# Attention, two layernorms and an int8 layer on one core: start loads in long rows, one bias copy, a ring of four, and new instruction orders

**Profiler page.** The page is one execution under the profiler, slowest core; times in us unless marked ns, Lnnn a source line. Parts: engine busy times, 40 slices in busy tenths (PEclk is TensorE's granted clock), DMA queues, the critical chain, the costliest instruction groups (busy, mean ns, idle before and its releaser), DMA issues.

```text
span 163.5 us, 4893 instructions
## 1 busy us (share of the span) xinstructions
PE 137.1 (84%) x1699; PEld 90.9 (56%) x1704; DVE 136.2 (83%) x335; ACT 124.5 (76%) x244; POOL 92.8 (57%) x204
## 2 busy tenths in 40 slices
PE   7879129999999999899999999999999898893220
PEld 6254026675576576767657867667677455462000
DVE  3579306889898999899999999999999898699893
ACT  3563206899889999899999999999999897893000
POOL 1188600761177863174269996985957822084892
PEclk9999955999999999999999999999999997799555
DMA  4897701000000101000010000102012001000035
GB/s 155 295 381 111 215 19 28 2 8 0 2 6 12 28 18 24 14 4 2 8 26 14 16 6 18 22 8 76 4 24 65 18 4 66 0 6 0 0 128 193
DMA packets 11017, 8.28 MB, mean 51 GB/s; under 512 B 6385, under 2 KB 9842, under 8 KB 10994
## 3 DMA queue, kind: packets, MB, share of 16 engines
q1 hardware_dynamic: 10706, 7.54, 16.3%
q10 hardware_dynamic: 288, 0.43, 0.8%
HBM read 4.69 MB, written 2.10 MB: 42 GB/s over the span
## 4 chain that ended last, share of the span: by engine, by line
PE 73%; DVE 13%; ACT 5%; issue 3%; SPq 3%; DMA 1%; POOLq 0%; POOL 0%; ACTq 0%; DVEq 0%
PE front_ps L790 19%; PE score_ps L730 12%; PE score_ps L727 9%; PE mix_ps L748 8%; PE side_ps L771 5%; PE side_ps L756 3%; ACT prob L487 3%; DVE nmax L606 3%; PE dense_ps L829 3%; PE front_ps L791 3%; SPq L363 2%; PE side_ps L759 2%; DVE stat L560 2%; PE dense_ps L814 2%; PE mix_ps L707 2%
## 5 line engine op out<-in xcount | busy, mean ns | idle before, releaser
L606 DVE TENSOR_REDUCE nmax<-front_ps 128x1 f32<-128x320 f32 (+21 forms) x137 | 87.9, 676 | 15.7 <-PE front_ps L791 14.2
L487 ACT ACTIVATE prob<-score_ps 128x512 bf16<-128x512 f32 x160 | 89.4, 601 | 13.4 <-PE score_ps L727 8.4
L790 PE MATMUL front_ps<-qkA 128*128 128x384 bf16 (+9 forms) x171 | 51.9, 334 | 1.1 <-DVE nmax L606 0.5
L730 PE MATMUL score_ps<-qkA 128*128 128x512 bf16 x96 | 36.1, 389 | 1.9 <-ACT prob L487 1.7
L791 PE MATMUL front_ps<-tab 128*128 128x32 bf16 (+2 forms) x176 | 32.4, 186 | 0.4
L748 PE MATMUL mix_ps<-qkv,prob 128*128 128x17 bf16 x640 | 32.1, 171 | 0.6 <-ACT prob L487 0.4
L748 PEld LDWEIGHTS mix_ps<-qkv,prob 128*128 128x128 bf16 x640 | 27.0, 96 | 7.4 <-ACT prob L487 1.0
L727 PE MATMUL score_ps<-qkA,kD 128*128 128x128 bf16 x256 | 24.8, 222 | 7.0 <-DMA qkA<-peakT 6.5
L790 PEld LDWEIGHTS front_ps<-qkA 128*128 128x128 bf16 x176 | 17.1, 97 | 11.1 <-issue 4.9
L727 PEld LDWEIGHTS score_ps<-qkA,kD 128*128 128x128 bf16 x256 | 15.4, 98 | 11.1 <-DMA qkA<-peakT 6.7
L416 POOL TENSOR_TENSOR rot<-qkv,tab 128x320 bf16<-128x320 bf16 x14 | 10.4, 745 | 18.1 <-ACT qkv L493 11.3
(11 more groups left out here) (73 smaller groups left out, 188.3 us busy)
## 6 DMA issues: line engine op xcount, KB each, us to landing
out<-fo SPq DMA_DIRECT2D x7, 256.0 KB, 2.2
kD<-in_own SPq DMA_DIRECT2D x3, 512.0 KB, 7.7
kD<-qkA SPq DMA_DIRECT2D x64, 16.0 KB, 1.9
xt<-in_xT SPq DMA_DIRECT2D x1, 768.0 KB, 7.0
qkA<-peakT SPq DMA_DIRECT2D x32, 4.0 KB
xt<-in_xT SPq DMA_DIRECT2D x2, 128.0 KB, 3.4
bfc<-in_bias SPq DMA_DIRECT2D x2, 128.0 KB, 9.8
out<-fo SPq DMA_DIRECT2D x2, 128.0 KB, 2.0
```

Source lines behind the costliest of these rows:

```text
L487: act.activation(prob[:, u % PROB_RING, :].rearrange("p (h t c) -> p t h c", h=GH, c=SUB), score_ps[u % SCORE_RING][:, :].rearrange("p (t ...
L606: dve.tensor_reduce(to, src, AX.X, ALU.max, negate=True).then_inc(max_ok, 1)
L730: mm = pe.matmul(score_ps[u % SCORE_RING][:, :].rearrange("p (t c) -> p t c", c=TOK), qkA[:, n, GH + g, TOK * j:TOK * (j + 1)], qkA[:, n, ...
L790: pe.matmul(bank, queries, qkA[:, n, GH + g:GH + g + fit, 0:wide], start=True, stop=False)
```

**Timings so far.**

- median of three executions: 163.32 us (163.1 to 164.58)
- profiled execution: 165.38 us, span 163.5 us
- PE busy (matmuls): 137.1 us, 84%
- DVE busy: 136.2 us, 83%
- ACT busy: 124.5 us, 76%
- POOL busy: 92.8 us, 57%
- TensorE clock, mean granted: 0.93 of full speed
- read from HBM / written: 4.69 MB / 2.10 MB

**Reference program.**

```python
q, k, v = x @ Wq + bq, x @ Wk + bk, x @ Wv + bv          # 16 / 4 / 4 heads of 16
q, k = q * cos + rotate_half(q) * sin, k * cos + rotate_half(k) * sin
attn = where(causal, q @ k.T * 16 ** -0.5, finfo.min)     # each key head serves 4 query heads
a = (softmax(attn) @ v) @ Wo
x1 = layernorm(x + a)                                     # x is the "residual" here
scale = max(absmax(x1), 1e-7) / 127                       # one per token
q8 = int8(clip(round(x1 / scale), -128, 127))
ffn = float16((q8 @ weight.T) * scale * w_scale + bias)   # weight is int8, 256 x 256
y = layernorm(x1 + ffn)                                   # fp32, 4 x 512 x 256
```

**Modification.** It has four parts.

1. On the host, `Wo`, the int8 weight and the residual are laid out so that each of the 128 partitions is one contiguous row: `wo` 128 x 512 bf16 (1 KB), `w8` 128 x 512 int8 (512 B), `xres` 128 x 4096 bf16 (8 KB). The loads read these rows.
2. The order of the loads: the third part of `xt` ahead of the second and third `own` (as it was), then `w8`, `wo`, `xres`, and the two broadcasts `wsc` and `bfc` last. The bias is loaded once and broadcast over the two tiles of a group by the access pattern. `w8` has a semaphore of its own, and step `w` waits for that alone, not for four loads.
3. The copied sums `mixs` and the reciprocals `rden` get a ring of four slots where two were.
4. The table `ORDER` has new lists for all five engines.

The branches for `DMA_TURNS = ()` and `POOL_SCALE = False` are not taken; `wait_turned`, `wait_unroped` and `wait_roped` then give the waits that stood there before.

```diff
-            for n in range(OWN_RING if FOLD else 0):
+            if FOLD:
+                sp.dma_start(kD[:, 0, :, :, :].rearrange("p g t c -> p (g t c)"), own).then_inc(own_in[0], 16)
+            sp.dma_start(xt[:, :, SEQ:], xT[:, :, SEQ:]).then_inc(xt_in[2], 16)
+            for n in range(1, OWN_RING if FOLD else 0):
                 sp.dma_start(kD[:, n, :, :, :].rearrange("p g t c -> p (g t c)"), own).then_inc(own_in[n], 16)
-                if n == 0:
-                    sp.dma_start(xt[:, :, SEQ:], xT[:, :, SEQ:]).then_inc(xt_in[2], 16)
-            sp.dma_start(wo[:, :, :], Wo.rearrange("(c p) d -> p c d", p=128)).then_inc(wo_in, 16)
-            sp.dma_start(w8[:, :, :], wT.rearrange("(c p) d -> p c d", p=128)).then_inc(dense_in, 16)
+            sp.dma_start(w8[:, :, :].rearrange("p c d -> p (c d)"), wT).then_inc(w8_in, 16)
+            sp.dma_start(wo[:, :, :].rearrange("p c d -> p (c d)"), Wo).then_inc(wo_in, 16)
+            sp.dma_start(xres[:, :, :].rearrange("p s d -> p (s d)"), x).then_inc(xres_in, 16)
             sp.dma_start(wsc[:, :], w_scale.rearrange("d a -> a d").broadcast_to([128, HID])).then_inc(dense_in, 16)
-            for m in range(2):
-                sp.dma_start(bfc[:, m, :], bias.rearrange("(a d) -> a d", a=1).broadcast_to([128, HID])).then_inc(dense_in, 16)
-            sp.dma_start(xres[:, :, :], x.rearrange("(s p) d -> p s d", p=128)).then_inc(xres_in, 16)
+            sp.dma_start(bfc[:, :], bias.rearrange("(a d) -> a d", a=1).broadcast_to([128, HID])).then_inc(dense_in, 16)
...
                 elif kind == "w":
-                    pool.wait_ge(dense_in, 16 * 4)
+                    pool.wait_ge(w8_in, 16)
...
-                    need(act, att_ok, u - 1)
-                    act.activation(mixs[:, u % 2, :], mix_ps[:, 0:HEADS * VA], ACT.Copy).then_inc(mixed_ok, 1)
+                    need(act, att_ok, u + 1 - SUMS_RING)
+                    act.activation(mixs[:, u % SUMS_RING, :], mix_ps[:, 0:HEADS * VA], ACT.Copy).then_inc(mixed_ok, 1)
...
     "sync": """
-        k0 g0 k1 k2 g1 g2 g3 g4 k3 k4 g5 k5 k6 k7 g6 g7 g8 k8 k9 g9 k10 g10 k11 k12 g11 k13 O0 g12 g13 k14 k15 O1 g14 g15 O2
+        k0 g0 k1 g1 g2 k2 k3 g3 g4 k4 k5 g5 g6 k6 k7 g7 k8 g8 g9 k9 k10 g10 k11 g11 g12 k12 g13 k13 k14 g14 O0 k15 O1 g15 O2
         O3 O4 O5 O6 O7 O8
...
+    arrays["wT"] = np.ascontiguousarray(arrays["wT"].reshape(KC, 128, -1).transpose(1, 0, 2)).reshape(128, -1)
+    arrays["Wo"] = np.ascontiguousarray(arrays["Wo"].reshape(KC, 128, HID).transpose(1, 0, 2)).reshape(128, -1)
+    arrays["x"] = np.ascontiguousarray(arrays["x"].reshape(ALL, 128, HID).transpose(1, 0, 2)).reshape(128, -1)
```

More of the change, by code:

```diff
@@ L46 @@
 FOLD = True
+DMA_TURNS = ()
+POOL_SCALE = False
 OWN_RING = 3
@@ L329, in ropes_before, with wait_turned, wait_unroped, wait_roped @@
             return sum((v in DVE_ROPES) == own for v in range(u))
+        def wait_turned(eng, u):
+            if u in DMA_TURNS:
+                eng.wait_ge(turned_in[u % 2], 16 * (SUBS + 1) * sum(v % 2 == u % 2 for v in DMA_TURNS if v <= u))
+            else:
+                eng.wait_ge(side_free, side_at("T", u) + 1)
+        def wait_unroped(eng, u):
+            if u in DMA_TURNS:
+                wait_turned(eng, u)
+            else:
+                eng.wait_ge(side_full, side_at("T", u) + 1)
+        def wait_roped(eng, u):
+            if u in DVE_ROPES:
+                eng.wait_ge(ropedv_ok, 2 * (ropes_before(u, True) + 1))
+            else:
+                eng.wait_ge(roped_ok, 2 * (ropes_before(u, False) + 1))
         slow_tiles = sum(len(DENSE[p]) for p in range(len(DENSE)) if p not in FAST)
@@ L365, in _ @@
                             .then_inc(own_in[u % OWN_RING], 16)
+                elif kind == "T":
+                    n, i = u // TILES, u % TILES
+                    sp.wait_ge(roped_set, 6 if FOLD else 4)
+                    wait_roped(sp, u)
+                    sp.dma_start_transpose(out=qkA[:, n, GH:, TOK * i:TOK * (i + 1)], in_=roped[:, u % 2, GH * TOK:BLOCKS * TOK])\
+                        .then_inc(turned_in[u % 2], 16)
+                    for t in range(SUBS):
+                        sp.dma_start_transpose(out=qkA[:, n, t, TOK * i:TOK * (i + 1)].rearrange("p (h c) -> p h c", c=SUB),
+                                               in_=roped[SUB * t:SUB * (t + 1), u % 2, 0:GH * TOK])\
+                            .then_inc(turned_in[u % 2], 16)
                 elif kind == "g":
@@ L463, in _ @@
                         pool.wait_ge(fw_ok, done)
[L464 removed]
+                    pool.tensor_tensor(f16[:, two, :], fo[:, part, :], bfc[:, :].unsqueeze(1).broadcast_to([128, len(ms), HID]), ALU.add).then_inc(f16_ok, len(ms))
                     pool.wait_ge(f16_ok, done)
@@ L643, in _ @@
                                       apply_absolute_value=True).then_inc(amax_ok, len(ms))
-                    dve.wait_ge(amax_ok, done)
-                    dve.tensor_scalar(qsc[:, part], amax[:, part], Q_EPS, 1.0 / 127.0, ALU.max, ALU.mult).then_inc(qsc_ok, len(ms))
-                    dve.wait_ge(qsc_ok, done)
-                    if LINEAR_ACT and u not in FAST:
-                        dve.tensor_copy(qscf[:, part], qsc[:, part])
-                    dve.reciprocal(qrec[:, part], qsc[:, part]).then_inc(qrec_ok, len(ms))
+                    if u in FAST or not POOL_SCALE:
+                        before = slow_tiles if POOL_SCALE else 0
+                        dve.wait_ge(amax_ok, done)
+                        dve.tensor_scalar(qsc[:, part], amax[:, part], Q_EPS, 1.0 / 127.0, ALU.max, ALU.mult)\
+                            .then_inc(qsc_ok, len(ms))
+                        dve.wait_ge(qsc_ok, done - before)
+                        if LINEAR_ACT and u not in FAST:
+                            dve.tensor_copy(qscf[:, part], qsc[:, part])
+                        dve.reciprocal(qrec[:, part], qsc[:, part]).then_inc(qrec_ok, len(ms))
                 elif kind == "q":
@@ L653, in _ @@
                     if u in FAST or not POOL_RATIO:
-                        dve.wait_ge(qrec_ok, done)
+                        dve.wait_ge(qrec_ok, done - (slow_tiles if POOL_SCALE else 0))
                         for m in ms:
```

135 lines of the change are left out of this document (70 added, 65 removed).

**Forecast.** It took a 6.5 us PE stall ahead of `S0` as the loss, with the engines evenly full after the start. Median 163.32 less 7.2 (loads 5.7, clock 1.5) gave 156.1 us, range 153.0 to 160.6.

**Outcome.** The kernel now needs 3.3% less time.

| | before | after |
|---|---|---|
| median of four executions each, side by side | 163.88 us (163.1 to 164.58) | 158.17 us (157.89 to 159.41) |
| profiled execution | 165.38 us | 157.89 us |
| its span | 163.5 us | 156.1 us |
| start of the first score `S0` | 23.59 us | 17.98 us |
| from there to the end of the span | 139.9 us | 138.1 us |

The ratio of the times is 0.967 (95% interval 0.959 to 0.974): faster, by 5.7 us between the medians. From profiled execution to profiled execution it is 7.49 us: 5.61 ahead of `S0`, 1.8 behind it, 0.1 outside the span.

A forecast was written before the change was run, and what follows sets the result against it.

The forecast's parts named there:

- The stall and its cause: Ahead of `S0`: PE waits 6.5 us for maxima, as the residual's 512-byte rows hold SP's first key-copy issue 9.2 us.
- The rival that the bytes outstanding hold the issue: SP's queue at the start: bytes, not row count, cause the hold, so nothing moves, 163.3 us; chance 0.06.
- The rival of the row length: Start loads: length doesn't matter, residual moves at 227 GB/s, `S0` at 20.6, clock falls, 160.3 us; chance 0.16.
- the prediction's step from long rows to 381 GB/s: Start loads: the residual in 8 KB rows takes 2.75 us from about 11.9, done at 14.6 us.
- `S0`: 17.98 us against 17.9: First score: loads end at 16.8, copies add about 1 us, so 17.9; gain 5.7 us (3.0 to 6.3).
- The clock: After `S0`: without the long PE idle time the clock stays at 2.4 GHz; gain 1.5 us (0 to 1.9).
- Costed at nothing: Lists, ring of four and cast of `w8` gain 0; the single bias copy gains only within the loads.
- better lists: Whole run: the new engine orders gain up to 3.8 us beyond the stall, 152.3 us; chance 0.07.
- of `L0`: First int8 matmul: PE waits up to 3.2 us for the cast of `w8`, 159.3 us; chance 0.05.
- a slower SP: SP's queue: key copies behind maxima cost up to 4.3 us per tile, 164.7 to 169.0 us; chance 0.04.
- the forecast's own spread: Total time from the ends of the start and clock gains: about 153.5 to 159 us, the forecast having chance 0.62.
- The last step of the sum: Total time: profiled execution lies 2.06 us above the median, so 7.2 comes off 163.32, giving 156.1 instead of 158.2.

The follow-up runs named there:

- the short rows alone: The kernel after with only the residual back in 2048 rows of 512 bytes, in its new place: 159.11 us, ratio 0.982.
- loads alone: The kernel after with the old order table and the old ring of two, keeping all new loads: 159.16 us, ratio 0.982.
- 32 matmuls in after: The kernel after with 32 instead of 24 matmuls on unused data at the start and five more ahead of `P2`: 157.62 us, ratio 0.978.
- 32 matmuls in before: The kernel before with 32 matmuls on unused data at the start and five more ahead of `P2`: 161.63 us, ratio 1.005.
- long residual, last: The kernel before with only the residual in 128 rows of 8 KB, still the last load: 159.87 us, ratio 0.985.
- The experiment made to isolate the term: The kernel before with 70 matmuls on constant data ahead of `S0`: 162.49 us, ratio 1.002.
- lists alone: The kernel before with the new order table and the ring of four, all old loads kept: 161.23 us, ratio 0.995.
- the repetition: Each kernel unedited, run again: after 159.63 us, by medians 0.991 of the kernel before; before 161.52 us, ratio to itself 1.004.

**Why the prediction was right.**

**The stall and its cause: right, with the parts not priced.** The hold of SP's queue behind the residual was read as the number of rows. The first copy's issue fell from 9.21 us to no more than 1.35 in the kernel after, stayed at 6.30 with the old loads under new lists, and came back as 5.50 us with the short rows alone. The rival that the bytes outstanding hold the issue is refuted: the same bytes in long rows, in the old place, left no issue above 1.68 us. That the issue path is held until most of the load has moved fits six profiles with short rows: the held issue ended 3.3 to 3.7 us ahead of the residual's landing, in the first at 18.36 against 21.7, with the short rows in the new place at 13.0 against 16.7. The Trainium skill (Perfetto Trace Analysis, "DMA Instruction — HWDGE (DVE, Sync)") has a DMA's record begin once its semaphores are satisfied and include a wait for the descriptor generator; the rows fit that, since the record that grows is not the many-row load's own (0.76 us) but that of the next issue; what it waited for inside, they don't show.

**The rival of the row length: its forecast refuted, its claim only in part.** With long rows `S0` came at 17.98 us and not at 20.6, and the clock stayed at 1.00 in 20 to 28 us. In 12 to 14 us long rows moved at 421 GB/s, short ones in the same place at 299, and loads alone, on the chip of the short ones, at 407. The Trainium skill (DMA: Bandwidth & Descriptors, "Specifications") has line rate from 512 bytes on; in these 2 us the rows disagree: 407 / 299 = 1.36 times. But the landing of the residual went mostly by the place. In the old place long rows landed at 19.3 us, short ones at 19.3 to 20.0 in four profiles and at 21.7 in the first, and in 12 to 16 us long rows there moved 253 GB/s, short ones 256 to 261 in three of the five. In the new place it was 14.9 to 15.9 us for long rows and 16.7 for short ones. So the prediction's step from long rows to 381 GB/s is borne out only in the new place; it did not separate the two, and costed them as one.

**`S0`: 17.98 us against 17.9, partly by luck.** The loads ended at 16.7 where the sum had 16.8, though the residual landed at 15.9 instead of 14.6: the bias landed 0.8 us behind it, where 2.2 had been costed for scale and bias. And the sum let the loads decide, with 1 us for the copies behind them, and PE come to `S0` at 17.3. In fact PE itself was last: it had no idle time ahead of `S0`, and came 0.7 us later than costed. The errors met.

**The clock: the fall is gone, its price is not shown.** 1.5 us were put down; the rest of the span shrank by 1.8. Of the profiles with fast projections, those without a fall have 137.8 (32 matmuls in after), 138.1 (after) and 138.8 us (loads alone) behind `S0`; those with one have 138.6 (32 matmuls in before), 139.0 (long residual, last) and 139.9 (before). But the first two have the new lists. Under the old lists 138.8 without a fall stands beside 138.6 to 139.9 with one, so a price can't be told from the spread, and part of the 1.8 may be the second fall of the earlier trace rows, at 136 to 142 us, which no other profile with the old loads has. The experiment made to isolate the term did not do it.

**Costed at nothing: right.** The lists, the ring, the single bias copy and the cast of `w8` bring no wait of weight. After 30 us one score waits for a transfer, 0.3 us for maxima, and `L0` has no wait for `wf`. With loads alone at 0.982 and lists alone at 0.995, little room is left for the rivals of better lists, of `L0` or of a slower SP.

**Two slips in the working, without effect on the forecast.** Against the rival of the bytes outstanding stood that more of them were outstanding when the bias copies were issued than at 9.15 us. By the earlier trace rows it is the reverse: at 8.0 us 4.69 - 1.05 - (3.30 - 4 x 0.381) = 1.9 MB had been issued and not moved, at 9.15 us 4.69 - (3.30 - 2.85 x 0.381) = 2.5 MB. The experiment refuted this rival, that argument didn't. And the forecast's own spread, from the ends of the two gains, is 163.32 - 8.2 = 155.1 to 163.32 - 3.0 = 160.3 us, not 153.5 to 159; the stated range covers it.

**The last step of the sum: mis-sized.** Against the profiled execution the sum was 165.38 - 7.2 = 158.2 us; the kernel after took 157.89 in its profiled execution and 158.17 in the median. The prediction then took off another 2.06 us, since the profiled execution was that much above the median, and called the low clock at 136 to 142 us the likely difference. That fall is indeed absent in the other profiles with the old loads (1.00 there). But the stall is no constant either: in four profiles with the old loads (the one with 70 matmuls apart) `S0` came at 20.32, 21.26, 21.44 and 23.59 us. The execution profiled for the prediction had the latest, and with 7.2 us the full loss was taken off a median that held less of it. The median lost 5.7, and 156.1 came out 2.1 too low.

**What the prediction had no row for.** In seven of the fourteen profiles the first projections take 0.82 us a pair instead of 0.50, PE reaches `S0` at about 20 to 20.5 us by its own work, and the stall is covered in part or whole. That would explain why the change gave less in the repetition, 159.63 us beside 161.05 where it had been 158.17 beside 163.88; only two of those executions were profiled. It is also luck for the forecast: 159.63 beside 161.05 is within the 1% that it called no change. In all fourteen profiles the span is `S0` plus 136.6 to 139.9 us, with the new lists 137.1 to 138.2, inside what the old ones have; so most of what the change did is at the start. Why the kernel before was slower in the first comparison (163.88 against 161.05 to 161.45) was not settled; its loads moved 121 GB/s in 12 to 16 us, and the residual landed 2.3 us later than in the repetition.

**What to carry to other kernels.**

Look for the issue with an abnormal duration on a queue, then at the load ahead of it: a load cut into thousands of short rows makes the next issue pay, and it should be laid out in long rows and put where nothing urgent stands behind it. Here either remedy alone gave most of the gain, so test them one at a time before crediting both. Price a stall as the gap between two arrivals, and ask of both how they vary: with one of them 2.5 us later, the same fix was worth far less. If the profiled execution is above the median, its largest stall is the first suspect, so don't take the whole stall off the median.

**What the runs showed of the hardware.**

The granted clock doesn't tell of the slow projections. The stretch of 4 to 11 us, first in the kernel after with pairs of 0.50 us, then in its repetition with pairs of 0.82:

```profile
4.00:11.00 7.00, 5.19 (x37) 2.36 (x38) 3.56 (x16) 3.66 (x6) 2.50 (x5) 1.00 0.94 334
```

```profile
4.00:11.00 7.00, 5.82 (x22) 1.90 (x23) 2.30 (x12) 2.50 (x4) 1.42 (x3) 1.00 0.96 351
```

Both show 1.00, yet the second has PE busy for longer with fewer matmuls. The factor of 0.82 / 0.50 = 1.6 is that of the score row at the two levels, 0.61 us at a granted 0.50 and 0.38 at 1.00, so 1.2 GHz would fit; the record doesn't show it. The Trainium skill (TensorE: Matmul & The Clock Gate, "Seeing it yourself") warns that clock events in traces have been unreliable, which these rows fit and don't prove. Why an execution starts in one way or the other is open. With 32 matmuls ahead five of six executions were below 158 us, with 24 one of twelve on another chip, but three of four in the first comparison started with 24 and took no more than 158.4; so the number of matmuls is not shown to decide it.
